# Decision trees: the output bias as one fp32r product over doubled rows

**Trace summary.** One profiled execution on the slowest core, in us unless ns is written; L12 is line 12 of the kernel. 1 busy time (PEld: TensorE's weight loads), 2 busy tenths in 40 slices (PEclk: granted clock), 3 DMA queues, 4 the chain that ended last, 5 costly groups with the idle time before them and its releaser, 6 DMA issues.

```text
span 647.0 us, 9287 instructions
## 1 busy us (share of the span) xinstructions
PE 583.4 (90%) x3248; PEld 404.4 (63%) x3248; DVE 413.0 (64%) x993; ACT 319.0 (49%) x506; POOL 117.0 (18%) x94
## 2 busy tenths in 40 slices
PE   9686999999978989889898989888899997999997
PEld 4474687888853746555554646455568885455597
DVE  4899436577578485667757585766755567543363
ACT  4073234344435565656657565755644343444441
POOL 1310241324000111114120311101112272100000
PEclk9989899999989999999999999999999999999998
DMA  4124704800005010010101010010000000000001
GB/s 108 53 60 105 204 2 114 179 20 0 1 7 157 0 48 3 5 46 1 49 0 49 0 49 0 16 33 0 1 2 0 1 1 0 0 1 1 1 2 32
DMA packets 43897, 21.85 MB, mean 34 GB/s; under 512 B 14656, under 2 KB 40971, under 8 KB 43862
## 3 DMA queue, kind: packets, MB, share of 16 engines
q1 hardware_dynamic: 43862, 21.40, 12.6%
HBM read 20.79 MB, written 0.52 MB: 33 GB/s over the span
## 4 chain that ended last, share of the span: by engine, by line
PE 67%; DVE 21%; ACT 5%; issue 5%; POOL 2%; DVEq 0%; ACTq 0%; POOLq 0%
PE ps L1614 9%; PE ps L1632 9%; PE ps L1708 8%; PE ps L1714 6%; PE ps L1838 5%; PE ps L1856 4%; PE ps L1669 3%; PE ps L1686 3%; PE ps L1364 2%; PE ps L1862 2%; DVE stat L883 2%; PE ps L1694 2%; DVE yt L877 2%; POOL rstd L521 2%; ACT cf L607 2%
## 5 line engine op out<-in xcount | busy, mean ns | idle before, releaser
L702 ACT ACTIVATE zr<-ps 128x512 fp32r<-128x512 f32 x96 | 57.5, 599 | 81.2 <-PE ps L1614 77.6
L521 POOL TENSOR_TENSOR rstd<-mv,minus_half 128x4 f32<-128x4 f32 x34 | 47.9, 1408 | 271.0 <-DVE mv L890 271.0
L1137 DVE SCALAR_TENSOR_TENSOR zr<-ps,zr 128x512 fp32r<-128x512 f32 x96 | 64.6, 689 | 49.6 <-ACT zr L702 49.1
L1714 PEld LDWEIGHTS ps<-wl,z 128*128 128x128 f32 x512 | 64.0, 192 | 17.5 <-ACT z L772 8.7
L1708 PE MATMUL ps<-cf,wl 128*128 128x512 f32 x128 | 65.3, 612 | 7.0 <-ACT cf L607 7.0
L1714 PE MATMUL ps<-wl,z 128*128 128x128 f32 x512 | 68.4, 276 | 0.0
L877 DVE TENSOR_TENSOR yt<-ps,z 128x512 f32<-128x512 f32 x32 | 22.1, 691 | 68.7 <-ACT z L777 41.0
L1335 DVE SCALAR_TENSOR_TENSOR z<-z,kc 128x512 f32<-128x512 f32 x48 | 34.5, 750 | 39.0 <-ACT z L831 37.3
L831 ACT ACTIVATE z<-ps,cols 128x512 f32<-128x512 f32 x48 | 32.9, 688 | 48.1 <-PE ps L1838 48.0
L1364 PE MATMUL ps<-filler 128*128 128x512 bf16 x217 | 54.8, 393 | 0.9 <-POOL filler L510 0.9
L772 ACT ACTIVATE z<-ps,vl 128x512 f32<-128x512 f32 x64 | 43.1, 687 | 24.0 <-PE ps L1708 23.9
(11 more groups left out here) (260 smaller groups left out, 1094.1 us busy)
## 6 DMA issues: line engine op xcount, KB each, us to landing
wl<-in_L_attn_W SPq DMA_DIRECT2D x16, 256.0 KB
big<-in_L_cond_weight SPq DMA_DIRECT2D x32, 64.0 KB, 1.8
arena<-in_L_cond_expert_wi SPq DMA_DIRECT2D x1, 1024.0 KB, 6.4
arena<-in_L_cond_expert_wo SPq DMA_DIRECT2D x4, 256.0 KB, 7.7
big<-in_L_ffn_q_w SPq DMA_DIRECT2D x2, 512.0 KB, 5.3
big<-in_L_ffn_k_w SPq DMA_DIRECT2D x2, 512.0 KB, 7.5
tree_v<-in_L_ffn_v_w SPq DMA_DIRECT2D x2, 512.0 KB, 7.0
arena<-in_L_cond_share_wi SPq DMA_DIRECT2D x1, 768.0 KB, 6.8
```

The source lines that it names most:

```text
L521: nc.gpsimd.tensor_tensor(rstd[:, half, :], mv[:, half, :, 1], minus_half[:, :], ALU.pow).then_inc(S_["rstd"], 1)
L702: nc.scalar.activation(hidden_part(h, n, 0), ps[h][:, n % 2, :], ACT.Relu).then_inc(S_[k + "_hi"], 1)
L1137: V.scalar_tensor_tensor(hidden_part(h, n, 1), ps[h][:, n % 2, :], 0.0, hidden_part(h, n, 0), ALU.max, ALU.subtract).then_inc(S_[k + "_lo" ...
L1714: ins = T.matmul(ps[h][:, 2, tok(h, i)], z(h, c)[:, tok(h, i)], wl[s][:, 4 * D + FF + c * D:4 * D + FF + (c + 1) * D], start=False, stop=( ...
```

**Old kernel.**

| | before |
|---|---|
| time, median of 3 (lowest to highest) | 647.52 us (647.44 to 648.12) |
| profiled execution: its own time, span | 648.9 us, 647.0 us |
| mean granted TensorE clock, as a share of 2.4 GHz | 0.989 |
| busy: TensorE, weight loads, VectorE, ScalarE, GpSimd | 90%, 63%, 64%, 49%, 18% |
| trees, 556.0 to 636.7 us of the span: TensorE busy | 80.7 us of 80.7 |
| the same stretch: VectorE, ScalarE busy | 40.3 us, 37.1 us |

**Reference program.**

```python
for _ in range(DEPTH):                                   # DEPTH = 4
    pw = node_w[cur]
    score = jnp.einsum('nd,nd->n', xf, pw) + node_b[cur]
    cur = 2 * cur + 1 + (score >= 0).astype(jnp.int32)
leaf = cur - N_NODES
sel = jax.nn.one_hot(leaf, N_LEAVES, dtype=xf.dtype)     # 16 leaves
hidden_all = jax.nn.relu(jnp.einsum('nd,ldh->lnh', xf, w1) + b1[:, None, :])
hidden = hidden_all * sel.T[:, :, None]
out = jnp.einsum('lnh,lho->no', hidden, w2) + sel @ b2   # sel @ b2 is the output bias
```

**Patch.**

`selt` is written in fp32r by the comparison itself; `selb` and the copy are gone. `leaf_val` becomes fp32r, so the leaf-number product is fp32r as well. The unused 16 rows of each tree now repeat the selection: the constants for the path and the goal are doubled, and the biases are loaded twice. `leaf_rows` holds the fp32r rounding of the biases (high part) in the first 16 rows of a tree and what is left over (low part) in the other 16; two VectorE operations make it ahead of the last experts. The bias product then takes 32 rows in fp32r. `lora`, which shared the memory of `selt`, gets memory of its own.

```diff
+    k[:, K_LOW] = -(p % QUAD >= LEAVES).astype(np.float32)
...
-                k[t * LEAVES + node, K_PATH + t * QUAD + leaf] = 1.0 if right else -1.0
+                k[t * LEAVES + node, K_PATH + t * QUAD + leaf::LEAVES][0:2] = 1.0 if right else -1.0
...
-            k[t * QUAD + leaf, K_GOAL] = sum(turns)
+            k[t * QUAD + leaf, K_GOAL] = k[t * QUAD + LEAVES + leaf, K_GOAL] = sum(turns)
...
-        leaf_val = sb("leaf_val", [P, P], BF16)
+        leaf_rows = sb("leaf_rows", [TREES * QUAD, D], F32R)
+        leaf_val = sb("leaf_val", [P, P], F32R)
...
-        selt = sb("selt", [TREES * QUAD, 2, HT])
-        selb = sb("selb", [TREES * QUAD, 2, HT], BF16)
...
+            lora_all = sb_once("lora_all", [TREES * QUAD, 2 * HT])
...
+        selt = sb("selt", [TREES * QUAD, 2, HT], F32R)
...
-        lora = selt[:, :, :].rearrange("p h n -> p (h n)")[:, 0:FF + D]
+        lora = lora_all[:, 0:FF + D]
...
-                load(leaf_b2[t * QUAD:t * QUAD + LEAVES, :], I[f"L1_ffn_{q}_b2"], "ld_n")
+                for r in range(t * QUAD, (t + 1) * QUAD, LEAVES):
+                    load(leaf_b2[r:r + LEAVES, :], I[f"L1_ffn_{q}_b2"], "ld_n")
...
+            dve.wait_ge(S_["ld_n"], 16 * (1 + 4 * TREES))
+            own.link(V.tensor_copy(leaf_rows[:, :], leaf_b2[:, :]))
+            V.scalar_tensor_tensor(leaf_rows[:, :], leaf_rows[:, :], kc[0:TREES * QUAD, K_LOW:K_LOW + 1], leaf_b2[:, :],
+                                   ALU.mult, ALU.add).then_inc(S_["p_hot"], 1)
             dve.wait_ge(S_["ld_g"], 16 * (4 + L2S + TYPES))
             experts("g", L2S + TYPES, L2S, type_mask, gate2b, enter_goal)
...
-                V.tensor_scalar(selb[:, h], ps[h][0:TREES * QUAD, 2, :], kc[0:TREES * QUAD, K_GOAL:K_GOAL + 1], None,
-                                ALU.is_equal).then_inc(S_["h_stb"], 1)
-            for h in HALVES:
-                dve.wait_ge(S_["h_stb"], h + 1)
-                V.tensor_copy(selt[:, h], selb[:, h]).then_inc(S_["h_stc"], 1)
+                V.tensor_scalar(selt[:, h], ps[h][0:TREES * QUAD, 2, :], kc[0:TREES * QUAD, K_GOAL:K_GOAL + 1], None,
+                                ALU.is_equal).then_inc(S_["h_stc"], 1)
...
-                        pe.wait_ge(S_["h_stb"], h + 1)
+                        pe.wait_ge(S_["h_stc"], h + 1)
...
-                    T.matmul(ps[h][:, 3, :], leaf_val[r, :], selb[r, h], start=True, stop=True).then_inc(S_["h_lb"], 1)
+                    T.matmul(ps[h][:, 3, :], leaf_val[r, :], selt[r, h], start=True, stop=True).then_inc(S_["h_lb"], 1)
...
-                r = slice(t * QUAD, t * QUAD + LEAVES)
+                r = slice(t * QUAD, (t + 1) * QUAD)
+                if n == 0:
+                    pe.wait_ge(S_["p_hot"], 5)
...
-                            ins = T.matmul(bank, leaf_b2[r, :], selt[r, h], start=False, stop=True)
+                            ins = T.matmul(bank, leaf_rows[r, :], selt[r, h], start=False, stop=True)
...
-                                ins = T.matmul(bank[:, tok(h, i)], selt[r, h, tok(h, i)], leaf_b2[r, :],
+                                ins = T.matmul(bank[:, tok(h, i)], selt[r, h, tok(h, i)], leaf_rows[r, :],
```

More of the change, by code:

```diff
@@ L74 @@
 LAG = {"e": 3, "g": 4}
-K_IOTA, K_LANG, K_HEAD, K_LEAF, K_SLOT, K_BAND = 0, 1, 4, 8, 16, 18
+K_IOTA, K_LANG, K_HEAD, K_LEAF, K_SLOT, K_LOW, K_BAND = 0, 1, 4, 8, 16, 17, 18
 K_IDENT, K_ROPEQ, K_ROPEK, K_VMASK = 32, 32 + P, 32 + 2 * P, 32 + 3 * P
@@ L307, in network @@
             g_xl g_w g_hid g_hi g_lo g_acc g_accc g_accd g_gx g_p1 g_p1c g_p2 g_p2c g_sum g_g1 g_g1c g_g2 g_gw g_gl g_ge g_out
-            ld_n h_w h_xl h_sc h_dec h_cnt h_stc h_stb h_lb h_lbc h_hid h_relu h_mask h_acc h_accc h_s h_sub h_exp h_pt h_o h_fin"""
+            ld_n h_w h_xl h_sc h_dec h_cnt h_stc h_lb h_lbc h_hid h_relu h_mask h_acc h_accc h_s h_sub h_exp h_pt h_o h_fin"""
         for n in names.split():
@@ L804, in _ @@
             copy(node_t[:, :], ps[0][:, 0, 0:TREES * LEAVES], "p_mmc")
-            act.wait_ge(S_["ld_n"], 16 * (1 + 3 * TREES))
+            act.wait_ge(S_["ld_n"], 16 * (1 + 4 * TREES))
             copy(path[:, :], kc[0:TREES * LEAVES, K_PATH:K_END], "p_mmc")
@@ L1780, in _ @@
             turns_back(0)
-            pe.wait_ge(S_["ld_n"], 16 * (1 + 3 * TREES))
+            pe.wait_ge(S_["ld_n"], 16 * (1 + 4 * TREES))
             T.transpose(ps[0][:, 0, 0:TREES * LEAVES], node_rows[:, :], ident[0:TREES * LEAVES, 0:TREES * LEAVES]
```

**Outcome.** New time over old: 0.9937, so faster.

| | before | after |
|---|---|---|
| time, median of 6 runs (lowest to highest) | 647.48 us (646.08 to 649.20) | 643.46 us (641.34 to 645.58) |
| ratio, with 95% interval | 1 | 0.9937 (0.9910 to 0.9965) |
| profiled execution: its own time, span | 648.9 us, 647.0 us | 641.35 us, 639.6 us |
| mean granted TensorE clock in it | 0.989 | 0.997 |

The change is faster by 4.0 us, with 1.8 us either way. The forecast was 644.6 us, with 643.7 as the lower end, 0.24 us above what was measured.

The account below looks back on a forecast made before the run. The prediction took TensorE to bound the kernel over the trees. Bias products save 2.5 + 0.8 = 3.3 us; leaf numbers and VectorE's operations give back 0.2 each; net 2.9 us, so 644.6 us, range 643.7 to 645.6.

Parts of the forecast that it names:

- TensorE sets the end over the trees: Over the trees, matmuls follow one another and VectorE and ScalarE finish ahead, so the kernel pays a bias product's full cost.
- The bias products of the first two trees: First two trees: each of four bias products goes from 1.05 to 0.42 us, saving 2.5 us.
- The 0.19: Bias products of the first two trees: 0.19 us is the price of leaving and entering a 16-row block, and stays.
- The third tree's bias products: Third tree: each half goes from 1.08 to 0.69 us, saving 0.8 us in all.
- The 0.69: Third tree, each half: 0.50 us for four fp32r products of 128 columns, plus 0.19 for the row block.
- Given back: 0.2 us for six leaf-number products in fp32r; 0.2 us delay from two VectorE operations ahead of the last experts.
- The copies that went from VectorE: Two vanished copies on VectorE lie beside busy matmuls and bring nothing.
- The net: Whole kernel: 2.9 us saved, giving 644.6 us.
- The range: Whole kernel: the time lies between 643.7 and 645.6 us.
- The strongest rival explanation: Posed with the follow-up runs: the change keeps TensorE's mean clock 0.002 or more higher, above all in the final products.

**Why the forecast had the right work and too narrow a range.**

The main cause of the gain is the bias product of the trees. With it back in fp32, and every other part of the change kept, the kernel took 648.60 us, 0.20% above the kernel before (interval 0.02% to 0.37%). A fit over the spans of 77 runs, with one slope for the clock, puts the changed kernel 3.11 us (+- 0.34) below the kernel before at the same granted clock, and the trace adds up to 3.05. The medians of the result, 647.48 and 643.46 us, lie 4.0 us apart; what that has beyond 3.1 goes mostly with the clock that the runs were granted.

- **TensorE sets the end over the trees: right.** It was busy for 84.00 of 84.00 us there before and for 80.33 of 80.33 after. The stretch from the first bias product to the final products became 3.56 us shorter, and 3.50 of it is what the bias products themselves lost.
- **The bias products of the first two trees, forecast to save 4 x 0.63 = 2.5 us: right.** Each went from 1.05 us in two records to 0.42 in one. That fits 0.23 for the fp32r product and 0.19 for the change of row block, which stayed. The 0.19 is not the whole price of the block, as the forecast read it: the full product behind it also took 1.06 us for 0.86, but it did so in both kernels, so the saving is untouched. No price of going from 16 to 32 rows shows; no run changed the rows alone. The Trainium skill ("FP8 and Floating Point Precision", TensorE Precision Notes) has true fp32 as four passes through the array; the trace agrees roughly, with 0.86 us for an fp32 product of 512 columns and 0.23 for an fp32r one.
- **The third tree's bias products, forecast to save 0.8 us: mis-sized.** They saved 2 x 0.49 = 0.98, because four fp32r products of 128 columns with the change of block took 0.59, not 0.69. The 0.69 had been read from products of 96 rows elsewhere in the kernel.
- **Given back, forecast 0.2 for the leaf-number products in fp32r and 0.2 for VectorE's two new operations: 0.39 and 0.14.** Two leaf-number products took 0.66 us instead of 0.53, for three trees. The two operations took 0.21 and 0.35 us, and TensorE ran 0.14 later behind them.
- **The copies that went from VectorE were to bring nothing: right.** With only the bias product back in fp32, those copies were still gone, and the kernel was 0.52 us (+- 0.40) above the kernel before at the same clock. The leaf numbers and VectorE's two new operations account for 0.53 of it (0.39 + 0.14), so nothing is left for the copies.
- **The net, forecast 2.9 us: 3.05 by the trace.** That it came so close is partly luck: the third tree saved 0.18 more than forecast, and the leaf numbers cost 0.19 more.
- **The range, 643.7 to 645.6 us: the step that failed.** It gives the granted clock no term, though the page showed it at 0.989; the three times of the kernel before, 0.7 us apart, did not show how far it moves. Spans of the changed kernel alone went from 639.5 us at 0.997 to 644.9 us at 0.987. Its six runs in the result had a mean clock of 0.9925, against 0.9908 in 29 other runs of the kernel before; at 0.43 us for each 0.001 that is 0.7 us, most of the 1.1 us by which 643.46 lies below the forecast. Twelve further runs, at 0.9895, had a median of 644.55 us, inside the range: which side of its end the median fell on was a matter of the draw.

The strongest rival explanation was that the change itself keeps the clock up, since sixteen unchanged final products took 3.54 us before and 2.00 us after. The runs don't bear it out: with the bias back in fp32 they took 2.00 us as well, and over 18 runs the changed kernel's mean clock was 0.9905, against 0.9908 before. It is not quite closed. Each of the six profiles has three ends of a tree. At nine of these 18 the bias products were in fp32, and the clock fell right behind two of the nine; at the other nine they were in fp32r, and it fell behind none. These are too few to tell, and the 3.11 us don't depend on it, as they hold at the same clock.

**What to carry to other kernels.**

A product of few rows that closes a bank cost no less than a full one here (1.05 us over 16 rows, 0.86 to 1.06 over 128). What paid was the type: the fp32 product over 16 rows became one fp32r product over the high and low parts in 32, at less than half its time (0.42 us). The other factor is one hot here, so the two parts of a bias are only picked and added. Add up such a gain from the starts of neighbouring records, and keep the cost of changing the block of rows, which stayed here. Where the gain is half a per cent, look at the granted clock of each execution before trusting a median of a few: compare at equal clock, or undo the one part and compare that.

**What the runs showed of the hardware.**

The clock falls at different places in different executions of the same kernel: in two profiles of the changed kernel the end of the last experts ran at 1.00 once and at 0.62 once, and over its 18 runs spans differed by up to 5.4 us. In that stretch TensorE had waited 3.35 us for VectorE in both executions, and the clock fell in only one. The Trainium skill ("TensorE: Matmul & The Clock Gate", What's actually happening) says that the chip's watch on TensorE's activity runs freely and doesn't restart with the kernel, which agrees with the moving places.

In the kernel before, the clock fell at the final products (0.52 over 3.5 us) right behind 84.00 us in which the records show TensorE busy throughout. This happened at the final products in one of the six profiles. With the bias back in fp32 for all three trees, the clock fell once inside the trees (0.98 over 85.60 us, all of them busy). The Trainium skill ("TensorE: Matmul & The Clock Gate", What's actually happening) has the lower clock follow idle time; these two falls differ, as the records show none there. What made the clock fall at these two places stays open.
